# dt projection with two token halves in TensorE's columns, a down weight load ahead of X2, decay rows one step later, weights behind the LN loads, on 8 cores

**Profile.** One profiled execution on the slowest core, in us unless ns is written; L12 is line 12 of the kernel. 1 busy time (PEld: TensorE's weight loads), 2 busy tenths in 40 slices (PEclk: granted clock), 3 DMA queues, 4 the chain that ended last, 5 costly groups with the idle time before them and its releaser, 6 DMA issues.

```text
span 5744.0 us, 80882 instructions; the slowest of 8 cores (5722.5 to 5744.0 us)
## 1 busy us (share of the span) xinstructions
PE 5470.3 (95%) x28564; PEld 2603.7 (45%) x29073; DVE 2593.9 (45%) x2936; ACT 2384.7 (42%) x3565; POOL 673.6 (12%) x806
## 2 busy tenths in 40 slices
PE   5899899899999999999999999999999997999999
PEld 2444444445554444444444444444434443444444
DVE  4777777565663061455555555555532113111111
ACT  5777887533333312333333333343343334332100
POOL 1444545300000000000000000000010000000000
PEclk8999999999999999999999999999999999999999
DMA  8666666433333333555555554555466556668554
GB/s 191 161 171 170 159 160 173 77 77 77 77 75 79 73 75 82 120 134 125 131 129 127 129 131 119 136 125 131 112 183 138 138 147 179 137 139 218 139 131 118
DMA packets 341545, 745.65 MB, mean 130 GB/s; under 512 B 27938, under 2 KB 201762, under 8 KB 320674
## 3 DMA queue, kind: packets, MB, share of 16 engines
q1 hardware_dynamic: 283890, 488.11, 29.8%
q0 software_dynamic: 54576, 251.94, 23.5%
q10 hardware_dynamic: 2688, 0.40, 0.0%
HBM read 798.55 MB, written 143.40 MB: 164 GB/s over the span
## 4 chain that ended last, share of the span: by engine, by line
PE 86%; DMA 9%; issue 2%; ACT 1%; DVE 1%; POOL 0%; POOLq 0%; DVEq 0%; ACTq 0%; SPq 0%
PE ps L752 20%; PE ps L1036 15%; PE ps L1044 15%; PE ps L1377 14%; PE ps L1510 8%; PE ps L479 8%; DMA WPF<-wpfx_scr 3%; DMA WD<-wdown_blk 2%; DMA X2A<-h_scr 1%; PE ps L1050 1%; DMA WPF<-win_blk 1%; PE ps L451 1%; PE ps L1015 1%; DMA wpfx_scr<-WPF 1%; PE ps L428 1%
## 5 line engine op out<-in xcount | busy, mean ns | idle before, releaser
L752 PE MATMUL ps<-XN,WB 128*128 128x512 bf16 (+2 forms) x5570 | 1106.7, 359 | 3.4 <-issue 0.2
L1036 PE MATMUL ps<-X,WGT 128*128 128x512 bf16 x3995 | 915.6, 380 | 18.1 <-issue 7.1
L1044 PE MATMUL ps<-X,WUP 128*128 128x512 bf16 x4016 | 919.0, 379 | 4.2
L479 PE MATMUL ps<-XNP,WPF 128*128 128x512 bf16 x3011 | 711.3, 390 | 97.7 <-DMA WPF<-wpfx_scr 54.6
L752 PEld LDWEIGHTS ps<-XN,WB 128*128 128x128 bf16 x5632 | 547.8, 97 | 559.7 <-issue 0.4
L1220 DVE SCALAR_TENSOR_TENSOR HPB<-ps,WUS,GTT 128x512 bf16<-128x512 f32 x256 | 192.1, 750 | 964.4 <-PE ps L1050 962.0
L1044 PEld LDWEIGHTS ps<-X,WUP 128*128 128x128 bf16 x4096 | 400.8, 98 | 483.3
L1036 PEld LDWEIGHTS ps<-X,WGT 128*128 128x128 bf16 x4096 | 391.0, 98 | 475.5 <-issue 13.9
L479 PEld LDWEIGHTS ps<-XNP,WPF 128*128 128x128 bf16 x3072 | 301.8, 100 | 462.3 <-issue 140.1
L1377 PE MATMUL ps<-X2A,WD 128*128 128x512 bf16 x2010 | 475.9, 382 | 37.2 <-DMA WD<-wdown_blk 32.6
L626 DVE SCALAR_TENSOR_TENSOR ps<-RAW,CONVW,ps 128x512 f32<-128x512 bf16 x576 | 432.3, 752 | 52.2 <-ACT ps L551 8.7
(11 more groups left out here) (179 smaller groups left out, 5785.4 us busy)
## 6 DMA issues: line engine op xcount, KB each, us to landing
WPF<-wpfx_scr SPq DMA_DIRECT2D x176, 512.0 KB, 5.3
CSREP<-cs_scr SPq DMA_DIRECT2D x64, 1024.0 KB, 6.6
WD<-wdown_blk POOLq DMA_DIRECT2D x32, 2048.0 KB, 16.0
LNU<-u_pfx SPq DMA_DIRECT2D x48, 1024.0 KB, 8.0
WB<-win_blk POOLq DMA_DIRECT2D x80, 512.0 KB, 6.6
WGT<-wgate_blk POOLq DMA_DIRECT2D x64, 512.0 KB, 6.0
WUP<-wup_blk POOLq DMA_DIRECT2D x64, 512.0 KB, 6.3
ECSREP<-ecs_scr SPq DMA_DIRECT2D x64, 512.0 KB, 5.9
```

The costliest lines, as they stand in the source:

```text
L479: ins = t.matmul(PS[n % 5][0:64 if idx == 0 else 128, :], lhs, XNP[c % 2][:, k, :], start=(k == 0), stop=(k == 15))
L752: ins = t.matmul(PS[n % 4][0:128 if i >= 1 else 64, 0:w], lhs, XN[:, k, o:o + w], start=(k == 0), stop=(k == 15))
L1036: ins = t.matmul(PS[bank_g(n)][:, :], WGT[p][:, k, :], X1[:, k, cols], start=(k == 0), stop=(k == 15))
L1044: ins = t.matmul(PS[bank_u(n)][:, :], WUP[p][:, k, :], X1[:, k, cols], start=(k == 0), stop=(k == 15))
```

**Starting point.**

| what | value |
|---|---|
| median of the runs (lowest to highest) | 5765.77 us (5743.74 to 6080.37) |
| profiled execution | 5745.57 us |
| its span, slowest core; all cores | 5744.0 us; 5722.5 to 5744.0 |
| mean granted TensorE clock | 0.986 to 0.987 |
| TensorE busy | 5470.3 us, 95% of the span |
| chain that ended last | PE 86%, DMA 9%, issue 2% |
| prefix, first to last projection matmul | 47.7 to 1082 us |
| one dt strip of a prefix chunk on the chain, at 243.38 us | 3.58 us, 16 matmuls |
| load of the fourth LN tile on the chain, at 25.72 us | 12.65 us |
| DCBB broadcast, issue to landing, min/median/max | 10.3/11.8/22.3 us |
| WPF read back from scratch, issue to landing, median | 5.3 us |
| WDB load, issue to landing, min/median/max | 14.8/16.0/48.7 us |

**Task.**

```python
xn = layernorm(x)                       # x: 2 x 8192 x 2048
# recurrent branch
z, xBC, dt = split(xn @ W_in.T)         # 4096, 6144, 64 columns
xBC = silu(conv4(xBC) + conv_b)
x, B, C = split(xBC)                    # x and B repeated to 64 heads
dt = softplus(dt + dt_bias)             # 64 heads
y = chunked_scan(x, dt, -exp(A_log), B, C, D)     # states decay with exp(cumsum(dt*A))
y = group_rmsnorm(y * silu(z)) * norm_weight
s = y @ W_out.T
# feed-forward branch
h = fwht(xn * SU_ug) / 64
h = silu(h @ W_gate.T * ...) * (h @ W_up.T * ...)
h = fwht(h * SU_dp) / 64
g = silu(h @ W_down.T * ...)
out = x + s * g
```

**Change tried.** The dt strip is done as two matmul streams, half the tokens each, one in TensorE's columns 0 to 63 and one in columns 64 to 127, into partitions 0 to 63 and 64 to 127 of one PSUM bank; two ScalarE reads put the halves side by side again, the second with a bias copy on the upper partitions. The prefix has 12 such strips (2 x 16 matmuls of 256 columns in place of 16 of 512), the main pass two in place of four (2 x 16 matmuls of 512 columns each, in place of 16). In the down product the weight tile w = 17 is issued ahead of the eight loads of the fourth X2 quarter, not behind. The broadcast of the decay rows is issued at step 6, not 5. The first weight loads wait for the fourth LN tile (the second load into buffer 0), not the third, and ScalarE ends that tile's rstd ahead of the next tile's sums.

```diff
@@ constants
-        DTBIAS = sb("DTBIAS", [64, 1], F32)
+        DTBIAS2 = sb("DTBIAS2", [128, 1], F32)
+        DTBIAS = DTBIAS2[0:64, :]
...
-            (CONVW[:], d_convw), (CONVB[:], d_convb), (DTBIAS[:], d_dtbias),
+            (CONVW[:], d_convw), (CONVB[:], d_convb), (DTBIAS2[0:64, :], d_dtbias), (DTBIAS2[64:128, :], d_dtbias),
@@ pool_prefix
-            g.wait_ge(LN_LD[2], 16)
+            g.wait_ge(LN_LD[0], 32)
             g.dma_start(out=WPDT[:], in_=d_windt).then_inc(C_PL, 16)
@@ pe_prefix
-                        lhs = WPDT[:, k, :] if idx == 0 else WPF[(16 * c + idx - 1) % 4][:, k, :]
-                        ins = t.matmul(PS[n % 5][0:64 if idx == 0 else 128, :], lhs, XNP[c % 2][:, k, :],
-                                       start=(k == 0), stop=(k == 15))
+                        if idx == 0:
+
+                            for e in range(2):
+                                ins = t.matmul(PS[n % 5][64 * e:64 * e + 64, 0:256], WPDT[:, k, :],
+                                               XNP[c % 2][:, k, 256 * e:256 * e + 256],
+                                               start=(k == 0), stop=(k == 15), tile_position=(0, 64 * e))
+                        else:
+                            ins = t.matmul(PS[n % 5][:, :], WPF[(16 * c + idx - 1) % 4][:, k, :], XNP[c % 2][:, k, :],
+                                           start=(k == 0), stop=(k == 15))
@@ act_prefix
-            for k in range(4):
+            for k in range(3):
                 act_ln_stat(a, k + 1)
                 act_ln_rstd(a, k)
+            act_ln_rstd(a, 3)
+            act_ln_stat(a, 4)
...
-                        a.activation(DTX[:], PS[n % 5][0:64, :], AF.Identity, bias=DTBIAS[:]).then_inc(P_EV, 1)
+                        a.activation(DTX[:, 0:256], PS[n % 5][0:64, 0:256], AF.Identity, bias=DTBIAS[:])
+                        a.activation(DTX[:, 256:512], PS[n % 5][64:128, 0:256], AF.Identity,
+                                     bias=DTBIAS2[64:128, :]).then_inc(P_EV, 1)
...
-                if idx == 5:
+                if idx == 6:
                     a.wait_ge(DT_DC, 16 * (c + 1))
@@ main pass
-        STRIPS = [FIVE if 17 <= i < 49 else FOUR for i in range(81)]
+        TWO = [(4, 512), (1028, 512)]
+        STRIPS = [TWO if i == 0 else FIVE if 17 <= i < 49 else FOUR for i in range(81)]
...
-                        lhs = WB[(i - 1) % 3][:, k, :] if i >= 1 else WPDT[:, k, :]
-                        ins = t.matmul(PS[n % 4][0:128 if i >= 1 else 64, 0:w], lhs, XN[:, k, o:o + w],
-                                       start=(k == 0), stop=(k == 15))
+                        if i == 0:
+                            for e in range(2):
+                                ins = t.matmul(PS[n % 4][64 * e:64 * e + 64, :], WPDT[:, k, :],
+                                               XN[:, k, o + 512 * e:o + 512 * e + 512],
+                                               start=(k == 0), stop=(k == 15), tile_position=(0, 64 * e))
+                        else:
+                            ins = t.matmul(PS[n % 4][:, 0:w], WB[(i - 1) % 3][:, k, :], XN[:, k, o:o + w],
+                                           start=(k == 0), stop=(k == 15))
...
-                        a.activation(DTM[:, o - 4:o - 4 + w], PS[n % 4][0:64, 0:w], AF.Identity,
-                                     bias=DTBIAS[:]).then_inc(B_EV, 1)
+                        a.activation(DTM[:, o - 4:o + 508], PS[n % 4][0:64, :], AF.Identity, bias=DTBIAS[:])
+                        a.activation(DTM[:, o + 508:o + 1020], PS[n % 4][64:128, :], AF.Identity,
+                                     bias=DTBIAS2[64:128, :]).then_inc(B_EV, 1)
@@ act_main and dve_main
-                    a.wait_ge(B_EV, 4)
+                    a.wait_ge(B_EV, 2)
@@ pool_down
-                if w == 17:
-                    g.wait_ge(D_MM, 32)
-                    pool_x2_load(g, 3)
                 if w >= 2:
                     g.wait_ge(D_MM, 32 * ((w - 2) // 16) + LASTG[(w - 2) % 16] + 1)
                 g.dma_start(out=WDB[w % 2][:], in_=d_wdown[m]).then_inc(D_WL[w % 2], 16)
+                if w == 17:
+                    pool_x2_load(g, 3)
```

More of the change, by code:

```diff
@@ L805, in dve_main @@
         def dve_main(v):
-            v.wait_ge(B_EV, 4)
+            v.wait_ge(B_EV, 2)
             v.wait_ge(DTF, 3)
```

**Estimate beforehand.** TensorE, 95% busy, was taken to set the end. Terms of 20 + 6 (dt strips), 18 (down weight), 25 (decay broadcast) and 3 (start) gave 72 us off 5750, or 5678 us, range 5640 to 5725.

**Effect.** The kernel now needs 1.1% less time.

The changed kernel takes 5690 us (5687.35, 5689.5 and 5691.43 us), the kernel before 5743.74 and 5765.77 us. Its ratio to the kernel before is 0.9886, with a 95% interval of 0.9841 to 0.9932: it is 0.7 to 1.6% faster. Executions in which the cores of a die showed a lower granted clock (one of the changed kernel, 6642.09 us at 0.83, and two of the kernel before, 6076.99 and 6080.37 us) are left out of every comparison. The profiled execution's span is 5685.8 us against 5744.0, so 58.2 us less.

What follows compares the result with a forecast made beforehand.

Steps and rivals of the forecast that it cites:

- decay broadcast: Prefix: broadcast one step later, behind the 1 MB LN load, takes 25 of 54.6 us weight waits; least certain term.
- down weight: Down product: tile w = 17, issued 12 us earlier and ahead of X2, arrives in time; 18 us of a 21.6 us wait.
- dt halves: dt strips, two halves side by side: 20 us in the prefix, 6 us from the four main strips (16.02 to about 9.5).
- The start: Kernel start: fourth LN tile's 12.65 us load falls to 7 to 8 without weights, which come later; 3 us.
- twelve prefix strips: Prefix dt strips: each falls from 3.58 to about 1.9 us, 12 x 1.7 = 20 us.

**Why the prediction was right about the time and wrong about the decay broadcast.**

**Main cause of the measured outcome.** Of the 58 us, about 23 to 25 come from the down weight that is no longer issued behind the 8 MB of X2, and 18 to 21 from the dt halves. The order of the down weight alone shortened the down product by 22.9 us (1037.5 to 1014.6 us), with the kernel at 0.9949 of the time before. The dt halves alone brought the end of the dt strips of the main pass forward by 21 us (1117.3 to 1096.1 us) and the end of the kernel by 18 (5744.0 to 5725.6 us). The start gave 7 us, the later broadcast 6.

**The down weight: right in mechanism, 18 us forecast, about 23 to 25 found.** The forecast was that the tile, issued 12 us earlier and ahead of X2, would be in time and that X2, landing later, would be eaten piece by piece. Between 4600 and 4900 us the longest wait for a down weight fell from 21.6 us to 1.3, all such waits together from 25.7 to 2.3, and TensorE waited 1.1 us for X2. The forecast took 18 of the 21.6 us, and it left out the clock. The stretches of the kernel before (us, five engines busy, granted clock, DMA share, GB/s) around the end of that wait:

```profile
4811.50:4816.00 4.50, 4.42 (x12) 1.73 (x13) 0.76 (x2) 1.79 (x3) 0.00 (x0) 0.55 0.00 0
4816.00:4840.00 24.00, 23.89 (x111) 10.88 (x111) 15.46 (x23) 18.51 (x33) 0.00 (x0) 1.00 0.00 1
```

Behind 21.5 us of idleness TensorE ran its next matmuls at a granted clock of 0.55 for 4.5 us, near its lower level of 1.2 GHz, before it was back at 2.4 GHz. At full clock that work takes about 0.55 x 4.5 = 2.5 us, an estimate, so taking the wait away saved some 2.0 us more than the wait.

**The dt halves: right in the strips, wrong in what the prefix keeps of them, 26 us forecast, 18 to 21 found.** The strips came out as the forecast read them from the scan's own column-half matmuls: 1.94 us in place of 3.58 in the prefix, 9.02 in place of 16.02 us in the main pass. The Trainium skill has the rule in "TensorE: Matmul & The Clock Gate", "Why this matters for your kernels": matmuls of few output rows whose outputs start at different groups of PSUM partitions land in different column groups and overlap. By that rule, the trace agrees: two halves side by side took 1.94 us where the same columns in one stream took 3.58. The step that failed is that twelve prefix strips would give 12 x 1.7 = 20 us. With the halves alone the main pass began only 14 us earlier: chunk 0 kept nothing (chunk 1 began at 159.0 us against 158.8, as chunk 0 waits for its weights), and chunks 1 to 10 kept 1.25 us of 1.70 each on average over the cores. A shorter strip on TensorE takes no work from ScalarE and VectorE. Rows of one chunk of the changed kernel, ScalarE's first:

```profile
405.33 1.28 ACT L576 ACT_TABLE_LOAD   x1
...
408.73 0.28 ACT L518 ACTIVATE LNST<-LNST,EPSC 128x1 f32<-128x1 f32 x1
...
409.00 1.68 DVE L616 TENSOR_SCALAR LNX<-LNU,LNST 128x2048 bf16<-128x2048 f32 x1 [2.61 <-ACT LNST L518]
...
417.12 0.68 DVE L625 COPY XNP<-ps 128x1024 bf16<-128x1024 bf16 x1
...
417.95 0.61 PE L429 MATMUL ps<-IDENT,LNX 128*128 128x128 bf16 x8 [1.95 <-DVE XNP L625]
```

ScalarE does the softplus of dt with a table load between its steps (the first row) and then the LN statistics; VectorE's normalisation waits 2.61 us for it, VectorE's queue stays full up to the copy at 417.12, and TensorE, which has come sooner, waits 1.95 us for that copy, where it waited 0.92 us in the same place before. Over all cores and nine chunks it is 1.94 us in place of 0.99. That takes 1.0 of each chunk's 1.7 us; part of it came back from shorter waits elsewhere, for weights (50.3 us in the prefix in place of 53.8, averaged over the cores) among them. In the main pass, where nothing waits behind the strips, all 7 us were kept.

**The decay broadcast: the step that was wrong, 25 us forecast, 6 found.** The forecast read the slow weight loads as a collision of the broadcast with a 1 MB LN load, said that the slow load was issued together with the broadcast, and expected that a later broadcast would find the LN load through and take 25 of the 54.6 us of waits. The trace of the kernel before says otherwise. Its slow load of 20.23 us was issued at 269.85 us, and the LN load ahead of it at 265.95. ScalarE's two DMA issues of that chunk are these:

```profile
264.99 0.46 ACTq L576 DMA_DIRECT2D dcc_scr<-DCC  x1
...
278.29 0.32 ACTq L581 DMA_DIRECT2D DCBB<-dcc_scr  x1
```

The broadcast came 8.4 us behind the slow load and cannot have slowed its first part; what stands 1 us ahead of the LN load is the write of the 64 decay rows, 4 bytes each, at step 3. The runs agree. With the broadcast at step 5 the changed kernel took 5693 to 5700 us, at step 6 it takes 5687 to 5691. What sets off the slow stretch is the write. Left out behind chunk 0, with every broadcast kept, the own-token LN load falls from 18.7 to 7.7 us, the weights' median from 5.2 to 4.6 us, the 49.9 us of waits to nothing and the span to 5616.6 us. Left in, with the broadcast left out, the LN load stays at 18.7 us. The packets of one such stretch (queue, packets, MB, their time as a share of 16 engines'), 257 to 261 us of the changed kernel:

```profile
q1 hardware_dynamic: 50, 0.20, 109.9%
```

Fifty packets of 4 KB took 110% of 16 engines' 4 us, so 1.10 x 16 x 4 / 50 = 1.4 us each; the median of such a packet of this queue over the run is 0.16 us. Reads that were issued behind the write land together some 20 to 28 us after it. So a broadcast one step later only leaves a stretch that has already begun.

The broadcast does matter, in another way: leaving it out saved 40 us, because the stretch then ends some 3 us sooner and the longest wait falls from 5.0 to 2.7 us. The price of a wait is not linear: 1.30 us of idleness was followed by a strip of 3.61 us at a granted clock of 1.00, 3.96 us by one of 5.30 us at 0.68. Averaged over all cores, the granted clock from the start of chunk 1 to that of the last chunk was 0.975 in the changed kernel, which is 2.0 us of a chunk of 81 us; it was 0.993 (0.5 us) without the broadcast and 0.998 (0.2 us) without the write. The forecast counted the waits alone. This is also why leaving out the write gave 69 us where the waits were 49.9.

The Trainium skill says in "DMA: Bandwidth & Descriptors", "Specifications", that the DMA does a read-modify-write for transfers below 512 B. The runs here show that 64 pieces of 4 bytes slow down the reads behind them; whether a read-modify-write is the reason, or why it lasts 20 us, no run here shows.

**The start: right in kind, 3 us forecast, 7 to 8 found.** The load of 12.65 us at 25.72 us, which the forecast took for the fourth LN tile, is the fifth; the fourth was issued at 20.40 us and took 12.28. With the weights behind them the two took 4.86 and 4.89 us, less than the 7 to 8 forecast, and the first dt matmul started at 40.0 us in place of 47.7. The forecast expected chunk 0 to wait for weights anyway and to keep 3 us. It waited 29.9 us for them in place of 32.7, so the whole chunk moved up, and chunk 1 began 7.0 us earlier. With the dt halves alone, and the start as before, neither moved (47.4 and 159.0 us). The waits of TensorE in the first 160 us after:

```profile
PE ps L429 <- DVE LNX L616: 34.1, 5, 20.4
PE ps L486 <- DMA WPF<-win_blk: 29.9, 5, 17.4
```

**The sum.** 72 us were forecast and 58 found, 5678 against 5690 us. That the total came this close is in part luck, as the errors partly cancelled: the broadcast was put 19 us too high and the dt halves 5 to 8, the down weight some 6 too low and the start 4.

**What stays open.** Why a write of 256 bytes in 64 pieces slows 4 KB reads for 20 us was not settled, nor whether the number of pieces, their size or their being a write matters. Nor was it tried to send the rows out in one piece, or over another queue; the 69 us are what the kernel gains when the write is left out, not what a mended write would give.

**What to carry to other kernels.**

When several loads land late together, list everything that was issued just before the first of them, small transfers too, and compare the same load at another moment: here 1 MB took 18.7 us behind a write of 64 pieces of 4 bytes and 7.7 us when that write was left out. Two transfers that seem to go together should be read to the hundredth of a microsecond, for here the suspected one was issued 8.4 us behind its supposed victim. Issue a transfer that is needed first ahead of the large ones, even if it waits in the same queue: 2 MB ahead of 8 MB shortened the stage by 23 us, with 1.1 us of new waiting in it. And a strip made shorter on TensorE is kept only where no other engine's chain is due right behind it: 7 of 7 us in the main pass, 14 of 20 in the prefix.

**What the runs showed of the hardware.**

- A DMA write of 64 pieces of 4 bytes was followed by some 20 us of slow reads on another queue. On all cores and in each of nine chunks a 1 MB read issued 1.5 to 3.6 us behind it took 12.0 to 19.9 us, and 5.6 to 8.4 us when the write was left out. In one such stretch 4 KB packets took 1.4 us each in place of 0.16.
- In the column halves 16 pairs of 256-column matmuls took 1.94 us, 0.12 us a pair, although each of the 32 has a weight load of its own with a median of 0.11 us, together 3.5 us. So the weight loads overlap too.
- Behind 3.96 us of idleness TensorE's granted clock was 0.68 over the next 5.3 us; behind 21.5 us it was 0.55 over the next 4.5 us; behind 1.30 us it was 1.00.
